# Mixture of experts: rows scattered to lists per expert, a loop over 106 expert tiles, and rows gathered back, in place of every expert on every row

## The diff under test

The second loop of statistics is dropped: the variance of a normalized row is computed as var / (var + eps), and one scale RS2 stands for both normalizations. The layer then has three stages, each a block with a barrier behind it.

The first finds each row's two experts, counts with matmuls how many earlier rows chose the same one (`earlier` is 1 where the contraction index is smaller than the output row, `ones` sums whole blocks), and scatters the row to the two places in `disp_d`, 98 indirect DMAs of 128 rows; 8 more write zero rows behind the lists. It also makes the tables `tile_expert`, `tile_row` and `y_slots`. W1 and the broadcast b1 are loaded meanwhile. The second stage runs 106 tiles of 128 list rows: a contiguous load at a row read from the table, two transposes, one expert's W1 as the moving operand (two matmuls of 512 columns), bias, GELU, four transposes, four matmuls of 256 columns with W2, bias, a store. The third gathers each row's two results (98 indirect DMAs) and adds them to X with their weights.

Four semaphores of earlier gather loops are also shared between stages; their order of work is the same.

```diff
+REG = NB * P + P
+NTILE = (2 * NB * P + NE * (P - 1)) // P
+NTILE += NTILE % 2
...
+        disp_d = nc.dram_tensor("dispatched", (NE * REG + P, D), F32, kind="Internal").ap()
+        y_d = nc.dram_tensor("expert_out", (NTILE * P, D), F32, kind="Internal").ap()
...
-                        v.reciprocal(rs_t[:, :], rs_t[:, :]).then_inc(s9_var, 1)
+                        do(v.reciprocal(rs_t[:, :], rs_t[:, :]))
+                        do(v.tensor_tensor(RS[:, :], MV[:, :, 1], rs_t[:, :], ALU.mult))
+                        do(v.tensor_scalar(RS[:, :], RS[:, :], EPS, None, ALU.add))
+                        do(v.reciprocal(RS[:, :], RS[:, :]))
+                        v.tensor_tensor(rs_t[:, :], rs_t[:, :], RS[:, :], ALU.mult).then_inc(s9_var, 1)
+                        do(v.tensor_tensor(lane_id[:, :], ident[:, :], iota_row[:, :], ALU.mult))
+                        v.tensor_reduce(lane[:, :], lane_id[:, :], AX.X, ALU.add)
+                        v.tensor_scalar(region[:, :], iota_row[:, 0:NE], float(REG), None, ALU.mult)
                         e.wait_ge(s9_sqrt, 1)
-                        with e.Fori(0, NB) as b:
-                            c.enter(b, 4)
-                            do(normal(t9[:, :], blk(X, b), b))
-                            c.up(v.bn_stats(stat6[:, 0, :], t9[:, :]))
-                            stand(e, c.sem, c.now)
-                            do(v.bn_aggr(mv1[:, :], stat6[:, 0, :]))
-                            do(v.tensor_copy(blk(MV2, b), mv1[:, :]))
-                        c.leave(NB)
-                        do(v.tensor_scalar(rs_t[:, :], MV2[:, :, 1], EPS, None, ALU.add))
-                        v.reciprocal(rs_t[:, :], rs_t[:, :]).then_inc(s9_var, 1)
...
+                        for i, nb in enumerate(sizes):
+                            e.wait_ge(d_slots, i + 1)
                             for r in range(nb):
+                                for k in range(2):
+                                    g.indirect_dma_start(out=disp_d, out_offset=bass.IndirectOffsetOnAxis(ap=slots[:, i * G + r, k:k + 1], axis=0),
+                                                         in_=xn4[i % 2][:, r, :], in_offset=None).then_inc(d_sent, 16)
+                        e.wait_ge(d_zero, 1)
+                        for x_ in range(NE):
+                            g.indirect_dma_start(out=disp_d, out_offset=bass.IndirectOffsetOnAxis(ap=zero_slots[:, x_:x_ + 1], axis=0),
+                                                 in_=zero_rows[:, :], in_offset=None).then_inc(d_sent, 16)
+                        e.wait_ge(d_sent, 16 * (2 * NB + NE))
...
+                        def turn(i):
+                            e.wait_ge(d_xn, i + 1)
+                            if i:
+                                e.wait_ge(d_xnT, i)
                             for k in range(KD):
+                                for r in range(sizes[i]):
+                                    ins = nc.tensor.transpose(bH[k][:, r * P:(r + 1) * P], xn4[i % 2][:, r, k * P:(k + 1) * P], ident[:, :])
+                            ins.then_inc(d_T, 1)
+
+                        turn(0)
+                        for i, nb in enumerate(sizes):
+                            e.wait_ge(d_xnT, i + 1)
+                            if i:
+                                e.wait_ge(d_read, i)
+                            for r in range(nb):
+                                for k in range(KD):
+                                    ins = m(bL[:, r * NE:(r + 1) * NE], xnT[:, k, r * P:(r + 1) * P], Wrsb[:, k, :], start=k == 0, stop=k == KD - 1)
+                            ins.then_inc(d_lg, 1)
+                            if i + 1 < len(sizes):
+                                turn(i + 1)
+                            e.wait_ge(d_both, i + 1)
+                            for r in range(nb):
+                                o = bR[:, r * NE:(r + 1) * NE]
+                                m(o, earlier[:, :], both[:, r, :], start=True, stop=False)
+                                for r2 in range(r):
+                                    m(o, ones[:, :], both[:, r2, :], start=False, stop=False)
+                                ins = m(o, ones[:, :], before[:, :], start=False, stop=True)
+                            ins.then_inc(d_rank, 1)
+                        e.wait_ge(d_both, len(sizes) + 1)
+                        m(bC[:, 0:NE], ones[:, :], before[:, :], start=True, stop=True).then_inc(d_cnt, 1)
...
+                        def scale(i):
+                            if i >= 2:
+                                e.wait_ge(d_sent, 16 * 2 * G * (i - 1))
+                            for r in range(sizes[i]):
+                                b = i * G + r
+                                ins = v.tensor_scalar(xn4[i % 2][:, r, :], blk(X, b), MV[:, b:b + 1, 0], RS2[:, b:b + 1], ALU.subtract, ALU.mult)
+                            ins.then_inc(d_xn, 1)
+
+                        do(v.memset(before[:, :], 0.0))
+                        scale(0)
+                        for i, nb in enumerate(sizes):
+                            n = nb * P
+                            e.wait_ge(d_T, i + 1)
                             for k in range(KD):
+                                ins = v.tensor_scalar(xnT[:, k, 0:n], bH[k][:, 0:n], gam[:, k:k + 1], bet[:, k:k + 1], ALU.mult, ALU.add)
+                            ins.then_inc(d_xnT, 1)
+                            if i + 1 < len(sizes):
+                                scale(i + 1)
+                            e.wait_ge(d_lg, i + 1)
+                            v.tensor_tensor(lg[:, 0:nb, :], bL[:, 0:nb * NE].rearrange("p (r x) -> p r x", r=nb),
+                                            br_b[:, :].rearrange("p (o x) -> p o x", o=1).to_broadcast([P, nb, NE]), ALU.add).then_inc(d_read, 1)
+                            stand(e, d_read, i + 1)
+                            for r in range(nb):
+                                c.up(v.max(mx8[:, r, :], lg[:, r, :]))
+                            stand(e, c.sem, c.now)
+                            for r in range(nb):
+                                c.up(v.max_index(ix8[:, r, :], mx8[:, r, :], lg[:, r, :]))
+                            v.tensor_tensor(d21[:, i * G:i * G + nb, :], mx8[:, 0:nb, 1:2], mx8[:, 0:nb, 0:1], ALU.subtract).then_inc(d_d21, 1)
+                            e.wait_ge(c.sem, c.now)
+                            do(v.tensor_copy(ixf[:, 0:nb, :], ix8[:, 0:nb, :]))
+                            c.up(v.tensor_copy(chosen[:, i * G * 2:(i * G + nb) * 2].rearrange("p (b k) -> p b k", k=2), ixf[:, 0:nb, 0:2]))
+                            for k in range(2):
+                                c.up(v.tensor_tensor(pick[k][:, 0:nb, :], iota_row[:, 0:NE].rearrange("p (o x) -> p o x", o=1).to_broadcast([P, nb, NE]),
+                                                     ixf[:, 0:nb, k:k + 1].to_broadcast([P, nb, NE]), ALU.is_equal))
+                            e.wait_ge(c.sem, c.now)
+                            v.tensor_tensor(both[:, 0:nb, :], pick[0][:, 0:nb, :], pick[1][:, 0:nb, :], ALU.add).then_inc(d_both, 1)
+                            e.wait_ge(d_rank, i + 1)
+                            do(v.tensor_tensor(place[:, 0:nb, :], bR[:, 0:nb * NE].rearrange("p (r x) -> p r x", r=nb),
+                                               region[:, :].rearrange("p (o x) -> p o x", o=1).to_broadcast([P, nb, NE]), ALU.add))
+                            for k in range(2):
+                                c.up(v.tensor_tensor(at[k][:, 0:nb, :], pick[k][:, 0:nb, :], place[:, 0:nb, :], ALU.mult))
+                            e.wait_ge(c.sem, c.now)
+                            for k in range(2):
+                                c.up(v.tensor_reduce(slots_f[:, i * G:i * G + nb, k], at[k][:, 0:nb, :], AX.X, ALU.add))
+                            e.wait_ge(c.sem, c.now)
+                            v.tensor_copy(slots[:, i * G:i * G + nb, :], slots_f[:, i * G:i * G + nb, :]).then_inc(d_slots, 1)
+                            for r in range(nb):
+                                do(v.tensor_tensor(before[:, :], before[:, :], both[:, r, :], ALU.add))
+                        v.memset(none[:, :], 0.0).then_inc(d_both, 1)
+
+                        e.wait_ge(d_exp, 1)
+                        do(v.tensor_scalar(wts[:, :, 0:1], wts[:, :, 1:2], 1.0, None, ALU.add))
+                        do(v.reciprocal(wts[:, :, 0:1], wts[:, :, 0:1]))
+                        do(v.tensor_tensor(wts[:, :, 1:2], wts[:, :, 1:2], wts[:, :, 0:1], ALU.mult))
+
+                        e.wait_ge(d_cnt, 1)
+                        do(v.tensor_copy(cnt[:, :], bC[:, 0:NE]))
+                        do(v.tensor_tensor(place[:, 0, :], cnt[:, :], region[:, :], ALU.add))
+                        v.tensor_scalar(zero_slots[:, :], place[:, 0, :], lane[:, 0:1], None, ALU.add).then_inc(d_zero, 1)
...
+                        do(v.tensor_scalar(t_e[:, :], t_e[:, :], -1.0, None, ALU.add))
```

(249 more changed lines are left out.)

262 lines of the change are left out of this document (98 added, 164 removed).

## What the kernel has to compute

```python
mu = jnp.mean(x, axis=-1, keepdims=True)
var = jnp.mean(jnp.square(x - mu), axis=-1, keepdims=True)
xn = (x - mu) * jax.lax.rsqrt(var + EPS) * gamma + beta      # x is itself _layernorm(x) of the residual
logits = jnp.einsum('bsd,de->bse', xn, Wr) + br              # E = 8
top_vals, top_idx = jax.lax.top_k(logits, K)                 # K = 2
w = jax.nn.softmax(top_vals, axis=-1)
w_full = jnp.einsum('bsk,bske->bse', w, jax.nn.one_hot(top_idx, E, dtype=w.dtype))
for e in range(E):                                           # W1: 256 x 512, W2: 512 x 256
    h = jax.nn.gelu(jnp.einsum('bsd,dh->bsh', xn, W1[e]) + b1[e], approximate=False)
    y_e = jnp.einsum('bsh,hd->bsd', h, W2[e]) + b2[e]
    y = y + y_e * w_full[..., e, None]
```

## The kernel as it stood

| | us |
|---|---|
| median of 3 runs | 19597.45 |
| lowest, highest | 19597.16, 19603.88 |
| the profiled execution's own time | 19602.56 |
| its span (first to last instruction) | 19600.8 |
| TensorE busy in the span | 13407.6 (68%) |
| VectorE busy in the span | 10995.0 (56%) |
| mean granted TensorE clock | 0.641 |

### Profiler output for the unedited kernel

One profiled execution on the slowest core, in us unless ns is written; L12 is line 12 of the kernel. 1 busy time (PEld: TensorE's weight loads), 2 busy tenths in 40 slices (PEclk: granted clock), 3 DMA queues, 4 the chain that ended last, 5 costly groups with the idle time before them and its releaser, 6 DMA issues. The chain is left out here.

```text
span 19600.8 us, 643818 instructions
## 1 busy us (share of the span) xinstructions
PE 13407.6 (68%) x241581; PEld 10018.2 (51%) x241582; DVE 10995.0 (56%) x66810; ACT 7137.1 (36%) x36969; POOL 3251.1 (17%) x3541
## 2 busy tenths in 40 slices
PE   0209978577777777777777777777777764556999
PEld 0103355366666666666666666666666642342434
DVE  7308878655555555555555555555555565443222
ACT  0009911144444444444444444444444431001111
POOL 1777766300000000000000000000000003750000
PEclk9999988655555555555555555555555556777999
DMA  0000033200000000000000000000000001330000
GB/s 21 15 5 2 2 88 96 48 3 3 3 3 3 3 3 3 3 3 3 3 3 3 3 3 3 3 3 3 3 3 3 3 2 56 105 85 11 3 4 4
DMA packets 177046, 303.88 MB, mean 16 GB/s; under 512 B 87956, under 2 KB 118000, under 8 KB 173682
## 3 DMA queue, kind: packets, MB, share of 16 engines
q0 software_dynamic: 131664, 225.03, 4.7%
q1 hardware_dynamic: 42530, 40.21, 0.6%
HBM read 242.27 MB, written 22.75 MB: 14 GB/s over the span
## 5 line engine op out<-in xcount | busy, mean ns | idle before, releaser
L881 PE MATMUL bank<-h_parts,w_lo 128*128 128x1 f16 x100000 | 4523.6, 166 | 1683.7 <-DVE h_parts L997 1683.7
L985 DVE TENSOR_REDUCE gate_in<-bank 128x2 f32<-128x10 f32 x25000 | 3402.4, 167 | 2700.4 <-PE bank L887 2700.4
L881 PEld LDWEIGHTS bank<-h_parts,w_lo 128*128 128x128 f16 x100000 | 3631.9, 105 | 2236.6 <-DVE h_parts L997 2204.8
L887 PE MATMUL bank<-h_parts,w_hi 128*128 128x2 f16 x100000 | 4204.2, 166 | 0.0
L887 PEld LDWEIGHTS bank<-h_parts,w_hi 128*128 128x128 f16 x100000 | 3633.3, 104 | 0.0
L813 ACT ACTIVATE sig_f<-gate_in 128x2 f32<-128x2 f32 x6250 | 1270.4, 203 | 6089.6 <-DVE gate_in L985 6089.6
L895 PE MATMUL bank<-xp,ident_b 128*128 128x6 bf16 x25000 | 1736.9, 179 | 1661.9 <-DVE gate_in L985 1470.3
L895 PEld LDWEIGHTS bank<-xp,ident_b 128*128 128x128 bf16 x25000 | 1239.1, 109 | 2348.3 <-DVE gate_in L985 2141.9
L861 POOL COPY B<-h_rows 128x256 f32 (+1 forms) x49 | 19.4, 396 | 12099.8 <-DVE h_rows L998 12099.8
L997 DVE TENSOR_TENSOR h_parts<-sig_o,tan_c 128x2 f16<-128x2 f32 x6250 | 1030.6, 165 | 1688.3 <-ACT tan_c L821 1688.3
L819 ACT ACTIVATE sig_o<-gate_in 128x2 f32<-128x2 f32 x6250 | 1269.2, 203 | 579.2 <-DVE gate_in L985 3.9
(11 more groups left out here) (267 smaller groups left out, 16330.4 us busy)
## 6 DMA issues: line engine op xcount, KB each, us to landing
ar_e<-ar_table,SE POOLq DMA_INDIRECT x832, 2.3
rows<-gat_table,SE POOLq DMA_INDIRECT x832
fe<-feat_table,SE POOLq DMA_INDIRECT x832, 2.7
sorted_edges<-B POOLq DMA_INDIRECT x782, 2.1
gat_table<-hrow SPq DMA_DIRECT2D x49, 130.0 KB, 1.9
feat_table<-B SPq DMA_DIRECT2D x1, 6272.0 KB, 19.7
X<-in_x SPq DMA_DIRECT2D x1, 6144.0 KB
out<-X SPq DMA_DIRECT2D x12, 512.0 KB
```

What stands on the lines that cost most here:

```text
L881: m(bG[n][:, h * SUMS:h * SUMS + 1], w_lo[:, k, n * KD + h, :], h_parts[:, k, 0:1], start=False, stop=False, skip_group_check=True)
L887: ins = m(bG[n][:, h * SUMS:h * SUMS + 2], w_hi[:, k, n * KD + h, :], h_parts[:, k, :], start=False, stop=k == KD - 1, skip_group_check=True)
L985: v.tensor_reduce(gate_in[:, n, :], bG[n][:, 0:KD * SUMS].rearrange("p (h c) -> p h c", c=SUMS), AX.X, ALU.add).then_inc(summed[n], 1)
```

## A guess before measuring

TensorE was taken as the limit of the last 1941 us; 230 + 660 + 132 + 15 = 1037 us would replace them, 904 us less, so 18695 us, with a range of 18570 to 18850 us.

## Measured

New time over old: 0.9603, so faster.

| | before | after |
|---|---|---|
| median, us | 19597.35 (4 runs) | 18820.84 (4 runs) |
| lowest, highest | 19597.16, 19603.88 | 18815.59, 18823.10 |
| profiled execution, span | 19602.56, 19600.8 | 18815.59, 18813.8 |
| TensorE busy | 13407.6 | 12406.2 |
| mean granted clock | 0.641 | 0.626 |

The ratio is 0.9603, 95% interval 0.959 to 0.9617: 777 us less. The forecast was 18695, with a range of 18570 to 18850, so the time lies in the range, 126 us above its likeliest case.

A forecast was written before the change was run, and what follows sets the result against it.

The forecast's parts named there:

- barriers and starts: Separate term of the new last layer's sum, beside its three stages: 15 us.
- the sign: Whole kernel: faster by over 0.2% given 0.97, within 0.2% 0.01, slower by over 0.2% 0.02.
- TensorE's expert products: End of the program, about 1941 us: TensorE is the limit, busy 274 of 300 us in the expert stretch.
- First stage: Twelve groups, a short one, the tables and the last scatters: 230 us.
- VectorE and TensorE taking turns: First stage, per group: scaled copies, logit matmuls, small operations, rank matmuls and slots in turn, about 16.5 us.
- hide: First stage: a group's eight scatters take some 10 us, 200 us for 160, and add no time.
- Second stage: Expert tiles: 6.2 us per tile, 660 us for 106, with each load queued behind a store awaiting the last result.
- TensorE's work per tile: Second stage: four times 512 columns' worth of matmuls and six transposes, about 4.6 us of TensorE.
- 1 to 2 us: Second stage: how long after TensorE wants it the load for the tile two ahead arrives.
- two issues: Second stage, load's delay: counted with 0.7 us for the last result and 2 to 2.7 us to land.
- Third stage: Final gathers: 98 at 1.25 us and a tail, 132 us.
- The strongest way to end slower: Second stage: each tile one exposed chain at low clock, near 16 us, 1700 us; kernel about 19730 us; slower 0.02.

## Afterwards

### Why the prediction was right, and which of its terms were too small

The change made the kernel 777 us faster (ratio 0.9603), where 904 us had been forecast. Against the forecast's stages, the first took 71 us more, the second 67 more and the third 1 less; 15 us had been forecast apart for barriers and starts, which lie inside the measured stages. That is 122 us more in all.

**What limits the kernel here, and the sign.** The prediction said that TensorE's expert products are the limit of the last layer. They are: the kernel of before with six of the eight experts left out took 18495.93 us, 1106 us less than the whole one beside it. That is the main cause of the measured gain: TensorE no longer computes products whose weight is zero. A row needs two experts' products and was given eight; the changed kernel computes 106 tiles of one expert each. The second cause is the statistics: with only the second statistics loop and the second scaling of the rows taken out, the kernel took 19476.49 us, 126 us less, 107 of them the second loop and most of the rest the second of two scaling passes per group. If the two add up, which no run tried, they are worth 1232 us, so building the lists, moving the rows, waiting for them and the eight tiles beyond the 98 that two experts per row fill give back some 450.

**First stage (finding the experts and scattering the rows), forecast 230 us, measured 301.** This step of the prediction failed. It counted VectorE and TensorE taking turns, 16.5 us a group of 512 rows, and let the group's eight scatters "hide" because 10 us at GpSimd's pace is less. The pace was nearly right (1.27 us a scatter), and so was the turn-taking: 15.8 us a group in the kernel with a third buffer, below. What it left out is the buffer. With two buffers, the scaled copy two groups on may not start before all eight scatters of its buffer have landed, and they start only when the slots are known, 2 us before the copy is due; VectorE then waited 9.4 us a group. Work that is shorter than the period still lengthened the period, to 22.5 us. With a third buffer for these rows the kernel took 18749.54 us, 71 us less, the period was 15.8 us and the stage 225 us. So the wait for the landed scatters, 76 us, is more than the whole miss of this stage. Both measured numbers hold a gap of 11.6 us between the end of the last scatter's issue and the next stage's first load, which belongs to the 15 us set aside for barriers and starts; without it the stage with a third buffer is 213 us, and the forecast's 230 was 17 us too much for the work itself.

**Second stage (106 tiles of 128 rows, one expert each), forecast 660 us, measured 727.** The mechanism was right: a tile's load is queued behind an earlier tile's store, which waits for that tile's result, and arrives after TensorE wants it. With the stores in GpSimd's queue the tile fell from 6.8 to 4.35 us and the kernel to 18580.59 us, 240 us less. TensorE's work per tile was forecast as 4.6 us; it is busy 4.58 us a tile in the changed kernel, but with the stores moved a whole tile took 4.35 us, so 4.6 was a little too much. The wait was mis-sized: "1 to 2 us" and 6.2 us a tile were forecast. Measured were 2.0 us for the load and 0.3 us more between the loaded rows' transposes and the next products, 6.8 us a tile. Part of the shortfall lies in the sync queue. The prediction charged two issues, which the trace shows as 0.36 us (store) and 0.33 us (load), but the load's issue begins 1.0 us after the store's in one half of the loop's body and 1.5 us in the other. In between the kernel reads the load's row from the table, and in one half the loop turns; which of these costs what no run tried.

**Third stage (gathering each row's two results), forecast 132 us, measured 131.** Ninety-eight gathers at GpSimd's pace of 1.25 us, taken from another gather loop of the same program, decided it; VectorE's two additions per block, 0.48 us each, hide.

**What was feared.** The strongest way to end slower was that every tile runs as one exposed chain of 16 us at a low clock. It did not happen: a tile took 6.8 us, as the loop's order keeps the next tile's W1 products and transposes between a tile's two halves, and TensorE's granted clock was 1.00 in the tile loop.

**Why leaving products out pays.** In the kernel of before, four matmul records begin 1.72 us before the next four, 0.43 us each, at a granted clock of 1.00. A 512-column float32 matmul is two records, so 0.86 us (timeline of before):

```profile
18059.83 1.88 PE L1539 MATMUL bank<-xnT,B 128*128 128x512 f32 x4
...
18061.55 1.88 PE L1528 MATMUL bank<-hT,W2sb 128*128 128x512 f32 x4
```

Sending 128 rows through one expert is worth four such matmuls, 3.4 us, in both kernels. There were 8 x 49 = 392 such products before and there are 106 after; the 286 left out are some 980 us, an estimate from this row. The Trainium skill, page "FP8 and Floating Point Precision", section "TensorE Precision Notes", says that a true float32 product takes four passes through the array. The trace agrees with it: 4 x 512 columns at 2.4 GHz would be 0.85 us, an estimate from that page.

### What to carry to other kernels

Computing only what a table asks for pays by the products it leaves out, but price the movement by its waits and not by its busy time: here the lists, scatters and gathers gave back over a third of what the missing products and statistics were worth, if those two add up. Do not queue a load behind a store that waits for a late result; moving the store, though its own transfer became slower, gave 240 us. A transfer hides only if its buffer is free when it is next wanted: ask when the transfer can start and when it has landed, and when the buffer is due again, and not only whether its work is shorter than the period. The two repairs, stores in GpSimd's queue and a third buffer, were not tried together.

### What the runs showed of the hardware

TensorE's granted clock was 1.00 at 99.4% busy over 440 us (the tile loop with the stores moved) and 1.00 at 67% busy with a pause of 2 us in every tile (the changed kernel), but 0.50 all through the changed kernel's first stage, where it was 49% busy, most of it with 8-column matmuls, and paused in every group. A lower mean in the kernel of before, 0.91, was not a price of density but the mixture of expert units at 0.99 and routers at 0.50.

When GpSimd had issued DMAs in a stage, the next stage began late. After the end of the last scatter's issue (17943.61 us, 0.97 us long) the first instruction of the next stage came at 17955.15 us, 10.6 us later, and from 17946 on neither an engine nor a DMA engine was busy. With a third buffer the same gap was 10.6 us again (17876.21 to 17886.78). With the stores moved to GpSimd a gap opened behind the tile loop, from the end of the last store's issue at 18436.07 to the first gather at 18447.44, 11.4 us. With the stores in the sync queue, the gathers began 2.5 us after the last store's issue had ended. This shows it for two stages; its cause was not tried. The lines of the changed kernel, and those of the kernel with the stores moved:

```profile
17943.61 0.97 POOL L1506 DMA_INDIRECT dispatched<-zero_rows,zero_slots  x1 [0.30 <-issue]
17955.15 1.28 ACT L1709 ACT_TABLE_LOAD   x1 [30.33 <-PEq L1489]
...
18679.91 0.34 SPq L1699 DMA_DIRECT2D expert_out<-yb  x1
18682.80 0.97 POOL L1839 DMA_INDIRECT yg<-expert_out,y_slots  x1 [738.22 <-PEq L1823]
```

```profile
18435.53 0.54 POOL L1707 DMA_DIRECT2D expert_out<-yb  x1 [2.72 <-DVE yb L1816]
18447.44 1.02 POOL L1847 DMA_INDIRECT yg<-expert_out,y_slots  x1 [11.36 <-PEq L1831]
```
